# Ranks counted while tokens are routed, and one shared PSUM bank instead of two in the attention

### Which function is being tuned?

```python
def _ffn(hidden_states, ...):                 # I = 512, E = 32 experts
    x = hidden_states.reshape(-1, h)
    shared_out = (silu(x @ shared_gate_w) * (x @ shared_up_w)) @ shared_down_w
    logits = x @ gate_w
    topk_ids = jnp.argmax(logits, axis=-1)
    scores = sigmoid(jnp.max(logits, axis=-1))[:, None]
    order = jnp.argsort(topk_ids)             # tokens grouped by expert
    sorted_x = (x * scores)[order]
    g = ragged_dot(sorted_x, routed_gate_w, tokens_per_expert)
    u = ragged_dot(sorted_x, routed_up_w, tokens_per_expert)
    d = ragged_dot(silu(g) * u, routed_down_w, tokens_per_expert)
    return shared_out + d[jnp.argsort(order)]

def _attn(x, ...):                            # 16 heads of 16, |q - k| <= 128
    q, k, v = split(x @ w_in.T + b_in)
    return x + softmax(where(allowed, q @ k.T * scale, NEG)) @ v @ w_out.T + b_out

x = x + 0.5 * _ffn(_layernorm(x))
x = x + _attn(_layernorm(x))
x = x + 0.5 * _ffn(_layernorm(x))
```

### What does the change do?

In the FFN: GpSimd keeps running sums of the one-hot tiles (`add_up`); TensorE makes each chunk's ranks from them with two matmuls in the other half of a logits bank (`count`), VectorE picks the token's own rank (`rank`). The normalization itself moves from GpSimd to VectorE (`scale`). `places` goes; what is left of it is done in `shared_ffn`, in slots of its first chunks. The clearing of the grouped rows is spread as 3 parts a group from the first group on, instead of 4 parts ahead and 2 a group. In the attention psT gets three banks and psM one; the table of jobs is laid out anew, with one "b" job a step; and the maxima of the next batch's first quad are stored before one of its loads.

```diff
...
-        PER_GROUP = s.PARTS // lead
+        PER_GROUP = (s.PARTS + lead - 1) // lead
...
-                def scale(i, k):
-                    u, n, un = seq(i, k), side(i, k), side(i, k, RING)
-                    pool.wait_ge(vare_ok, u + 1)
-                    pool.tensor_tensor(rstd[n][:], vare[n][:], neg_half[:], ALU.pow).then_inc(rstd_ok, 1)
-                    pool.wait_ge(rstd_ok, u + 1)
-                    if positive(uses(i, k)):
-                        pool.wait_ge(xn_out[n], 16 * uses(i, k))
-                        pool.wait_ge(t_ok, u - 1)
-                    hold(pool, pool_passed)
+                def root(i, k):
+                    u = side(i, k)
+                    pool.wait_ge(vare_ok, seq(i, k) + 1)
+                    pool.tensor_tensor(rstd[u][:], vare[u][:], neg_half[:], ALU.pow).then_inc(rstd_ok, 1)
+                def add_up(i, k):
+                    pool.wait_ge(oh_ok, seq(i, k) + 1)
                     for j in range(J):
-                        last = pool.tensor_scalar(xn[n][:, j, :], x[un][:, j, :], mv[n][:, j, 0:1], rstd[n][:, j:j + 1],
-                                                  ALU.subtract, ALU.mult)
-                    last.then_inc(xn_ok, 1)
+                        at = J * seq(i, k) + j
+                        pool.wait_ge(sums_ok, at + 1)
+                        pool.tensor_tensor(sums[:, ds(at + 1, 1), :], sums[:, ds(at, 1), :],
+                                           onehot[:, ds(chunk_of(i, k) * J + j, 1), :], ALU.add).then_inc(sums_ok, 1)
...
+                def scale(i, k):
+                    n, u, un = seq(i, k), side(i, k), side(i, k, RING)
+                    dve.wait_ge(rstd_ok, n + 1)
+                    if positive(uses(i, k)):
+                        dve.wait_ge(xn_out[u], 16 * uses(i, k))
+                        dve.wait_ge(t_ok, n - 1)
+                    for j in range(J):
+                        last = dve.tensor_scalar(xn[u][:, j, :], x[un][:, j, :], mv[u][:, j, 0:1], rstd[u][:, j:j + 1],
+                                                 ALU.subtract, ALU.mult)
+                    last.then_inc(xn_ok, 1)
+                def rank(i, k, bank):
+                    n, c = seq(i, k), chunk_of(i, k)
+                    dve.wait_ge(rank_ps, n + 1)
+                    dve.tensor_tensor(hit[bank][:], psO[bank][:, J * E:2 * J * E].rearrange("p (j e) -> p j e", j=J),
+                                      onehot[:, ds(c * J, J), :], ALU.mult).then_inc(hit_ok, 1)
+                    dve.wait_ge(hit_ok, n + 1)
+                    dve.tensor_reduce(ranks[:, ds(c * J, J)], hit[bank][:], AX.X, ALU.add).then_inc(ranked, 1)
...
                         dve.tensor_tensor(h[m % 2][:], act_g[m % 2][:], psU[m % 2][:], ALU.mult).then_inc(h_ok, 1)
+                        at = at_slot(i, m - 4)
+                        if at:
+                            rank(*at, m % 2)
                         at = at_slot(i, m - 2)
                         if at:
-                            route(*at)
...
                                           ALU.subtract).then_inc(hlo_ok, 1)
+                        at = at_slot(i, m + 1)
+                        if at:
+                            scale(*at)
                         at = at_slot(i, m + 2)
                         if at:
                             norm(*at)
...
+                def count(i, k, bank, beside):
+                    n = seq(i, k)
+                    if not beside:
+                        bank_free(bank)
+                        former[bank] = []
+                    pe.wait_ge(sums_ok, J * n + J)
+                    out = psO[bank][:, J * E:2 * J * E].rearrange("p (j e) -> p j e", j=J)
+                    pe.matmul(out, ones_bf[:], sums[:, ds(J * n, J), :], start=True, stop=False)
+                    pe.matmul(out, upper_bf[:], onehot[:, ds(chunk_of(i, k) * J, J), :], start=False,
+                              stop=True).then_inc(rank_ps, 1)
+                    former[bank] = former[bank] + [(hit_ok, n + 1)]
...
-def places(nc, s, tag, onehot, top_logit, score, place, tile_run, run_expert, run_end, more_quads, ones_bf, upper_bf, ident):
...
+                def first_places():
+                    dve.wait_ge(made, 3)
+                    dve.wait_ge(total_ps, 1)
+                    step(dve.tensor_scalar(n_i[:], total, float(P - 1), None, ALU.add))
+                    step(dve.tensor_scalar(t_i[:], n_i[:], 7, None, ALU.arith_shift_right))
+                    step(dve.tensor_copy(t_e[:], t_i[:]))
+                    step(dve.tensor_tensor_scan(cum[:], t_e[:], zero[:].broadcast_to([P, E]), 0.0, ALU.add, ALU.add))
+                    step(dve.tensor_tensor(tiles_ahead[:], cum[:], t_e[:], ALU.subtract))
+                    step(dve.tensor_scalar(start_of[:], tiles_ahead[:], float(P), None, ALU.mult))
+                def places(n):
+                    ts, u = slice(n * PART, (n + 1) * PART), n % 2
+                    step(dve.tensor_tensor(starts[u][:], tokens.onehot[:, ts, :], start_of[:].unsqueeze(1).broadcast_to([P, PART, E]),
+                                           ALU.mult))
+                    step(dve.tensor_reduce(start[u][:], starts[u][:], AX.X, ALU.add))
+                    dve.tensor_tensor(place[:, ts], tokens.ranks[:, ts], start[u][:], ALU.add).then_inc(place_ok, 1)
...
+                def place_slot(c, m):
+                    if c < 2 and (c, m) != (0, 0):
+                        places(KI * c + m)
+                    elif (c, m) == (2, 0):
+                        ranks_of_experts()
+                    elif (c, m) == (2, 2):
+                        own_of_experts()
+                    elif (c, m) == (3, 0):
+                        flags_of_tiles()
+                    elif (c, m) == (3, 2):
+                        counts_of_quads()
+                    elif (c, m) == (3, 3):
+                        tables()
...
+                if scatter:
+                    first_places()
+                    places(0)
                 lo_of(0, 0)
                 if scatter:
...
-        S_BANKS, T_BANKS = 3, 2
+        S_BANKS, T_BANKS, M_BANKS = 3, 3, 1
         psT = [ps(f"psT{v}", [P, 512]) for v in range(T_BANKS)]
         psS = [ps(f"psS{v}", [P, 512]) for v in range(S_BANKS)]
         psC = ps("psC", [P, 512])
-        psM = [ps(f"psM{v}", [P, 512]) for v in range(2)]
+        psM = [ps(f"psM{v}", [P, 512]) for v in range(M_BANKS)]
...
-        SLOTS = [(0, "a", "m", 1, 0), (0, "b", "x", 0, 1), (0, "b", "x", 1, 1), (1, "b", "c", 3, -1),
-                 (2, "b", "p", 0, 1), (3, "b", "p", 1, 1),
-                 (4, "a", "m", 2, 0), (4, "b", "t", 0, -1), (4, "b", "t", 1, -1), (5, "b", "c", 0, 0),
-                 (6, "b", "o", 0, -1), (7, "b", "o", 1, -1),
-                 (8, "a", "m", 3, 0), (8, "b", "p", 2, 1), (9, "b", "c", 1, 0), (10, "b", "p", 3, 1),
-                 (11, "b", "v", 0, 1), (12, "a", "m", 0, 1), (13, "b", "c", 2, 0), (14, "b", "v", 1, 1)]
+        SLOTS = [(0, "a", "m", 1, 0), (0, "b", "x", 0, 1), (1, "b", "x", 1, 1), (2, "b", "p", 0, 1), (3, "b", "p", 1, 1),
+                 (4, "a", "m", 2, 0), (4, "b", "c", 3, -1), (5, "b", "t", 0, -1), (6, "b", "t", 1, -1), (7, "b", "o", 0, -1),
+                 (8, "a", "m", 3, 0), (8, "b", "o", 1, -1), (9, "b", "c", 0, 0), (10, "b", "p", 2, 1), (11, "b", "p", 3, 1),
+                 (12, "a", "m", 0, 1), (12, "b", "c", 1, 0), (13, "b", "v", 0, 1), (14, "b", "v", 1, 1), (15, "b", "c", 2, 0)]
+        LAST_BANK = (len(SLOTS) - 1) % 1
         AHEAD = [("x", 0), ("x", 1), ("p", 0), ("p", 1), ("p", 2), ("p", 3), ("v", 0), ("v", 1)]
...
+                        maxima_in(b + 1, 0)
                         spread(b + 1, 2)
-                        maxima_in(b + 1, 0)
...
-                            jobs_at(st - 1, "b")
+                            if st > 0:
+                                jobs_at(st - 1, "b")
+                            elif positive(b):
+                                job("c", 2, b - 1, LAST_BANK, 1 - v)
```

More of the change, by code:

```diff
@@ L8 @@
 from contextlib import ExitStack
+from dataclasses import dataclass
 import concourse.bass as bass
@@ L48, in __init__ @@
         self.HD = self.D // self.H
+@dataclass
+class Tokens:
+    onehot: object
+    top_logit: object
+    ranks: object
+    sums: object
+    tile_run: object
+    run_expert: object
+    run_end: object
+    more_quads: object
 def ds(start, size):
@@ L105, in lead_ffn @@
         J, KD, D, KI, I, CH, E = s.J, s.KD, s.D, s.KI, s.I, s.CH, s.E
-        assert per * lead == s.NCH and per in (2, 4) and lead % 2 == 0 and lead >= 8
+        onehot, top_logit, ranks, sums = tokens.onehot, tokens.top_logit, tokens.ranks, tokens.sums
+        assert per * lead == s.NCH and per == KI and lead % 2 == 0 and lead >= 8
         RING = 4
         LAST = lead - 1
-        PER_GROUP = s.PARTS // lead
+        PER_GROUP = (s.PARTS + lead - 1) // lead
+        assert PER_GROUP * (lead - 4) <= s.PARTS
         DOWN_AT = {1: (0, 1), 2: (2, 3)}
```

(122 more changed lines are left out.)

240 lines of the change are left out of this document (69 added, 171 removed).

### Where does the old version spend its time?

How to read it: one execution, slowest core, us unless ns; L and a number is a source line. 1 busy time by engine, 2 the same in 40 slices (tenths; PEclk the granted TensorE clock), 3 DMA queues, 4 the chain that set the end, 5 groups by cost and what they waited for, 6 DMA issues and landing times. The chain is left out here.

```text
span 4878.0 us, 100485 instructions
## 1 busy us (share of the span) xinstructions
PE 4442.2 (91%) x27994; PEld 3573.9 (73%) x27997; DVE 2716.9 (56%) x8171; ACT 2084.5 (43%) x4288; POOL 2548.3 (52%) x2445
## 2 busy tenths in 40 slices
PE   7959997999996999999999999997959799999998
PEld 6848886888885666666666666666848688888777
DVE  5654442333334777877777777775654333333355
ACT  2325532333332555555555555562325333333322
POOL 7925403455553445544554555547926545644355
PEclk9979998999997999999999999998979899999999
DMA  7737623333333445545554545434527533333277
GB/s 253 239 119 229 202 89 109 118 120 129 125 122 94 143 148 151 151 138 153 145 154 135 156 146 150 147 108 156 173 78 254 179 118 118 131 126 122 72 239 226
DMA packets 531008, 727.69 MB, mean 149 GB/s; under 512 B 43600, under 2 KB 390224, under 8 KB 530768
## 3 DMA queue, kind: packets, MB, share of 16 engines
q1 hardware_dynamic: 478544, 557.25, 37.4%
q0 software_dynamic: 52224, 167.82, 10.3%
HBM read 430.77 MB, written 292.03 MB: 148 GB/s over the span
## 5 line engine op out<-in xcount | busy, mean ns | idle before, releaser
L1998 DVE CUSTOM_DVE_ANT_0 at_masked<-at_psS,at_beyond 128x256 f32<-128x256 f32 (+1 forms) x2048 | 909.2, 485 | 312.2 <-PE at_psS L2119 282.3
L1879 ACT ACTIVATE at_probT<-at_psT 128x384 f32<-128x384 f32 x1024 | 454.4, 491 | 259.1 <-PE at_psT L2137 257.0
L1876 ACT ACTIVATE at_probT<-at_psT 128x512 f32<-128x512 f32 x512 | 305.8, 598 | 448.8 <-PE at_psT L2134 448.8
L2119 PE MATMUL at_psS<-at_k_st,at_q_st 96*128 96x256 f32 (+1 forms) x2048 | 484.2, 319 | 7.1 <-DMA at_q_st<-stack_d 5.3
L1806 POOL TENSOR_SCALAR_AFFINE_SELECT at_probT<-at_probT 128x512 f32<-128x512 f32 x384 | 245.3, 639 | 465.0 <-ACT at_probT L1879 367.9
L2119 PEld LDWEIGHTS at_psS<-at_k_st,at_q_st 96*128 96x128 f32 x2048 | 390.3, 195 | 46.0 <-DVE at_nmax L1998 12.8
L2137 PE MATMUL at_psT<-at_q_st,at_k_st 98*128 98x384 f32 x1024 | 388.9, 381 | 8.0 <-ACT at_probT L1879 4.8
L2149 PE MATMUL at_psC<-at_probT,at_v_col 128*32 128x256 f32 (+1 forms) x4096 | 386.7, 449 | 5.5 <-POOL at_probT L1810 1.7
L1810 POOL TENSOR_SCALAR_AFFINE_SELECT at_probT<-at_probT 128x512 f32<-128x512 f32 x384 | 243.6, 634 | 237.4 <-ACT at_probT L1876 237.4
L2137 PEld LDWEIGHTS at_psT<-at_q_st,at_k_st 98*128 98x128 f32 x1024 | 203.2, 199 | 81.3 <-ACT at_probT L1879 67.0
L2134 PE MATMUL at_psT<-at_q_st,at_k_st 98*128 98x512 f32 x512 | 244.7, 479 | 12.7 <-DMA at_q_st<-at_mT_lo 11.6
(11 more groups left out here) (429 smaller groups left out, 14031.1 us busy)
## 6 DMA issues: line engine op xcount, KB each, us to landing
stack_d<-at_pr_hi SPq DMA_DIRECT2D x128, 512.0 KB, 2.8
at_k_st<-stack_d SPq DMA_DIRECT2D x128, 384.0 KB, 4.3
at_q_st<-stack_d SPq DMA_DIRECT2D x256, 192.0 KB, 4.8
stack_d<-at_pr_lo SPq DMA_DIRECT2D x128, 256.0 KB, 3.1
grouped_d<-zeros SPq DMA_DIRECT2D x20, 1024.0 KB, 7.7
f2e_x<-grouped_d SPq DMA_DIRECT2D x148, 128.0 KB, 2.1
routed_d<-f2e_o SPq DMA_DIRECT2D x148, 128.0 KB, 1.7
f1e_x<-grouped_d SPq DMA_DIRECT2D x144, 128.0 KB, 2.1
```

The costliest lines, as they stand in the source:

```text
L1876: act.activation(probT[t][:, 2 * i:2 * i + 2, 0:2 * P], bank[:].rearrange("p (h q) -> p h q", h=2), ACT.Exp).then_inc(ex_ok, 1)
L1879: act.activation(probT[t][:, i, :], bank[:, 0:3 * P], ACT.Exp).then_inc(ex_ok, 1)
L1998: last = dve.tensor_tensor_reduce(masked[(S_AT[t] + i) % S_BANKS][:, n * 2 * P:n * 2 * P + w].rearrange("p (a c) -> p a c", c=P), psS[(S_A ...
L2119: last = pe.matmul(psS[(S_AT[t] + i) % S_BANKS][:, n * 2 * P:n * 2 * P + w], q_st[g][0:ROWS, head, t * P:(t + 1) * P], k_st[g][0:ROWS, hea ...
```

### How fast was the old version?

| | us |
|---|---|
| median of 3 runs | 4886.31 |
| the profiled execution, its own time | 4879.54 |
| its span | 4878.0 |
| PE busy | 4442.2 (91%) |
| DVE busy | 2716.9 (56%) |
| ACT busy | 2084.5 (43%) |
| POOL busy | 2548.3 (52%) |
| attention, by its tiles' instructions | about 1556 to 3305 |
| 122 to 244 us (routing): PE / DVE / POOL busy, of 122 | 116.4 / 80.0 / 117.9 |
| 244 to 366 us (holds f1's placement): PE busy, granted clock | 67.9, 0.73 |
| 1830 to 3500 us (mostly attention): PE / DVE / ACT busy, of 1670 | 1546.6 / 1262.5 / 882.7 |

### Faster or slower?

Run time went up by 6.9%.

| | before | after |
|---|---|---|
| median, us | 4886.63 (4 runs) | 5226.37 (4 runs, 5219.91 to 5233.31) |
| ratio, 95% interval | 1 | 1.0695 (1.0675 to 1.0714) |
| span of the profiled execution, us | 4878.0 | 5231.7 |

A forecast was written before the change was run, and what follows sets the result against it. The prediction took the serial placement stage to be on the path and attention to be set by TensorE's order. Placement, routing and attention gains summed as 4886 - 94 - 10 - 10 = 4772 us, range 4700 to 4840 us.

The forecast's parts named there:

- The placement: FFN, between routing and shared stage: the serial stage of about 47 us leaves the path in both FFNs, 94 us gained.
- The routing stage: FFN routing: normalization moves from GpSimd (1220 ns an instruction) to VectorE (408 ns), 10 us gained over both FFNs.
- The caution that VectorE comes close to full: FFN routing: VectorE gains 6.5 us a group plus ranks in groups of some 30 us, so part of the gain is lost.
- The exp banks: Attention: TensorE waited visibly 2.5 us in 1170 us for exp, so a third bank removes little visible waiting.
- The single bank: Attention: waits up to 5.4 us a batch nearly cancel against no step having three jobs; 10 us gained over 32 batches.
- the rival that named the single bank: Attention: one bank costs TensorE 4 us a batch net, 128 us, ending near 4910 us; slower by over 0.2% given 0.06.

### Why was the prediction wrong?

The forecast was 4772 us (4700 to 4840 us); the kernel takes 5226 us. In the traces the FFN part is 72 us shorter, not 104 us, and the attention 426 us longer, where 10 us less was forecast. The table of the attention puts two sorts of jobs between the score matmuls: m, the transpose of the row maxima, in the middle of a step, and all others, here the b jobs, at its end. The main cause of the loss is there: **with one bank for all jobs, TensorE stands in front of a job until ScalarE and VectorE have read the job before it out of that bank, and the score matmuls behind it in its program stand with it.** With the new job table on two job banks, and a piece of GpSimd's work (the residual, below) a step later, the kernel took 4842.7 us; the same kernel with one job bank and three exp banks took 5138.1 us: 295 us for giving up the bank (247 us, 5226.4 against 4979.3, with that work where the change has it). The second cause is a collision that the new table makes with GpSimd's order: 137 us with two job banks, 88 us with one. Bank by bank, from the kernel with only the FFN part changed:

| kernel | us | step |
|---|---|---|
| before (three measurements) | 4878.9 to 4888.9 | |
| FFN part alone | 4824.9 | -54 |
| + new table, residual a step later, two job banks | 4842.7 | +18 |
| + residual back in step 8, as in the change | 4979.3 | +137 |
| + all jobs but m in one bank, m in the other | 5064.1 | +85 |
| + m in that bank too (one bank unused) | 5234.6 | +170 |
| + the free bank to exp: the whole change | 5226.4 | -8 |

Not all rows were timed on one chip. By the ratios to the kernel before on the same chip the steps are -53, +7, +143, +86, +173 and -17 us.

**The placement: right.** It was said that the serial placement stage of 47 us would leave the path in each FFN, 94 us in all, because the little that remains hides behind the first loads and transposes. From the last token transpose of the routing stage to the first gate matmul it took 74.4 us before and 27.3 us after in the first FFN, 74.3 and 25.7 us in the second: 47.1 + 48.6 = 95.7 us. Between that matmul and the attention the first FFN then took 5.7 us longer than before, which the forecast did not have.

**The routing stage: wrong, in sign.** It was said that handing the normalization to VectorE would bring 10 us over both FFNs. VectorE did the work in 405 ns an instruction where GpSimd took 1220 ns, but of TensorE's waits for it before (34.9 us in the first FFN) 15.1 us were one wait, and only 5.3 us fell between 130 and 270 us. In the first FFN the stage's last token transpose moved by 0.7 us, 275.6 to 274.9; in the second, first to last transpose took 263.2 us instead of 247.4 us, with VectorE busy 220.4 us of 264 after 157.9 us of 248 before. Without the one long wait at its start, TensorE's waits for normalized tokens in that stage fell from 11.8 to 7.4 us, but new ones came: 6.7 us for GpSimd's running sums and 6.4 us for VectorE's at_top (0.2 us before). The chain of a chunk now goes VectorE, GpSimd (the root), VectorE, and GpSimd stood 145.6 us in front of the roots for VectorE's variance, 6.8 us before. The caution that VectorE comes close to full was right and priced too low. Which of these made the 15.8 us was not tested.

**The exp banks: right.** It was read from TensorE's 2.5 us of waits in 1170 us that a third exp bank brings little. It brings 8 us of 5234 us, 17 us by the ratios, or nothing.

**The single bank: the step that failed.** It was said that the job behind each maxima transpose waits for mT_lo, the small subtraction that empties m's bank, at 1.4 us a time up to 4 x 1.4 = 5.4 us a batch, and that this nearly cancels against steps with fewer jobs: 10 us gained. The wrong job was looked at. The job behind m waits hardly at all (8.6 us for mT_lo in 20 batches); m itself waits. The table has a b job at the end of the step before each of them: 15 before 0, 3 before 4, 7 before 8, 11 before 12. With two banks they alternated. In one bank m has to wait until ScalarE and VectorE have read that b job, and in their programs both take it up only after the first half of the next step's exps and maxima. The changed kernel, timeline of all engines around step 12 (start us, us, engine, line, operation, idle before and what ended it):

```profile
2406.42 0.39 PE L2106 MATMUL at_psM<-at_xT_hi,at_w_lo 128*128 128x512 f32 x1
...
2407.10 0.87 ACT L1923 ACTIVATE at_probT<-at_psT 128x384 f32<-128x384 f32 x2 [1.88 <-PE at_psT L2185]
2407.33 0.64 PE L2197 MATMUL at_psC<-at_probT,at_v_col 128*32 128x256 f32 x8
...
2407.79 0.42 DVE L2042 CUSTOM_DVE_ANT_0 at_masked<-at_psS,at_beyond 128x256 f32<-128x256 f32 x1
2407.86 0.69 ACT L1906 ACTIVATE at_pr_hi<-at_psM,at_bqk 128x512 fp32r<-128x512 f32 x1
...
2408.59 0.75 DVE L2010 SCALAR_TENSOR_TENSOR at_pr_lo<-at_psM,at_bqk,at_pr_hi 128x512 fp32r<-128x512 f32 x1 [0.36 <-ACT at_pr_hi L1906]
...
2409.47 0.33 PE L2116 MATMUL at_psM<-ident,at_nmax 128*128 128x128 f32 x1 [1.50 <-DVE at_pr_lo L2010]
```

The projection's last matmul starts at 2406.42 us; ScalarE comes to it at 2407.86 us, behind two exps, VectorE at 2408.59 us, and the transpose can start at 2409.47 us, with TensorE idle for 1.50 us. The score matmul behind it starts at 2409.55 us. These waits were 121.5 us in 20 batches, 6.1 us a batch; moving only m to another bank took 170 us away (5234.6 to 5064.1 us). That 5.4 us a batch lies near 6.1 us is luck: it was worked out from another wait, which stood once a batch in the step with three jobs. And nothing cancelled: the rival that named the single bank put its net price at 4 us a batch, 128 us, where 295 us were measured.

**The collision with GpSimd: not seen.** In step 8 GpSimd begins the next batch's residual (the sum that the output job adds to its product), and first waits for both output jobs of the batch before. The old table had them in steps 6 and 7, the new one has them in 7 and 8, so GpSimd stands until VectorE reaches the second one in step 9, and the masks on the exp's results, which are behind it in GpSimd's program, come late. GpSimd and TensorE in the changed kernel, timelines, same columns:

```profile
2460.55 0.73 POOL L1840 TENSOR_TENSOR at_res<-at_x,at_xn 128x256 f32<-128x256 f32 x1 [7.87 <-DVE at_o L2021]
...
2463.31 0.63 POOL L1854 TENSOR_SCALAR_AFFINE_SELECT at_probT<-at_probT 128x512 f32<-128x512 f32 x1
```

```profile
2464.00 1.51 PE L2197 MATMUL at_psC<-at_probT,at_v_col 128*32 128x384 f32 x8 [2.23 <-POOL at_probT L1854]
...
2467.10 0.63 PE L2106 MATMUL at_psM<-at_xT_lo,at_w_hi 128*128 128x512 f32 x1
...
2470.30 0.85 PE L2197 MATMUL at_psC<-at_probT,at_v_col 128*32 128x384 f32 x8
...
2472.70 0.40 PE L2106 MATMUL at_psM<-at_xT_hi,at_w_lo 128*128 128x512 f32 x1
```

GpSimd stood 7.87 us, TensorE 2.23 us behind it. With the residual a step later GpSimd stood 2.0 us a batch for the output job instead of 7.9, TensorE's wait for the mask was gone, and the kernel took 88 us less (137 us with two job banks).

**The clock: left out of the sum.** The last fence shows another part of the price. After the gap eight psC matmuls take 1.51 us and a 512-column matmul 0.63 us, the 1.2 GHz level (granted clock 0.50 from 2464 to 2470 us); from 2470.30 us on they take 0.85 and 0.40 us, the 2.4 GHz level. But the same gap one batch earlier cost nothing of the clock:

```profile
2399.75 0.85 PE L2197 MATMUL at_psC<-at_probT,at_v_col 128*32 128x384 f32 x8 [2.24 <-POOL at_probT L1854]
```

Of the 20 gaps of this kind in 1900 to 3238 us, every second one, 10 in all, is followed by the slow level; the clock also falls elsewhere, as to 0.60 in 2443 to 2447 us, behind a wait of 1.50 us. Over the 20 batches the granted clock fell from 0.99 to 0.91, and TensorE was busy 119.4 us longer with the same matmuls, 6.0 of the 13.9 us a batch; about 87 of these 119 us are the clock, if busy time goes with it (an estimate from the two rows). So in this stage a wait cost more than its length: the whole loss is 13.9 us a batch at 7.9 us of added idle time, 1.8 times, and the waits for the mask, 32 x 2.2 = 70 us with one job bank and 32 x 2.5 = 80 us with two, were worth 88 and 137 us when they were taken away, 1.3 and 1.7 times. The Trainium skill, page "TensorE: Matmul & The Clock Gate", section "A second HAM failure mode: psum-queue depth-cycling", tells of a kernel in which short idle times of TensorE between groups of matmuls, while it cycles through PSUM banks, make the clock swing between its two levels, and the loss is in throughput. This case's trace agrees, with a granted clock of 0.91 after 0.99.

**What stays open.** The attention of before took 17 us longer in the trace of the kernel with only the FFN part than in that of the kernel before, with the same code. Why the clock falls after one gap and not after the next of the same length is open too. And the 85 us for the b jobs in one bank were measured as a whole, not job by job; a table that gives m a place with no b job in the step before it was not tried.

### What carries over to other kernels?

When buffers of a shared kind are cut to one, look at the instruction that comes next into the buffer in program order, and at when the readers of the one before it come to it in their own order: the distance between these two, not the reader's duration, is the wait. Before a buffer is handed to another use, read how long that use waits for want of it (here 2.3 us in 1060), and what the use that gives it up would wait without it. When jobs are moved in a table, check every engine that waits for them for what stands behind that wait in its queue: here the output jobs moved by one step, and that cost 88 to 137 us through an engine that neither writes nor reads their bank.

### What did the runs show of the hardware that was not expected?

- A gap of 2.23 us on TensorE was followed by about 6 us of matmuls at the 1.2 GHz level (0.63 us for 512 columns, then 0.40 us), but only in every second batch: after the other ten of 20 such gaps the matmuls ran at the 2.4 GHz level at once.
- GpSimd took 1220 ns for a subtract-and-multiply of 128x256 float32 for which VectorE took 405 ns.
- A VectorE product of 128x128 with both operands in SBUF, which takes 0.29 us at its median, took 1.65 us while GpSimd ran a 2.38 us subtraction of 128x1024 beside it, and ended 0.15 us after it. A VectorE instruction that reads one operand from PSUM, begun at 3801.05 us under the same subtraction, took 0.29 us. Of 30 such products in the second FFN's routing stage 12 took 1.63 to 1.86 us, of those in the kernel before 3 took 1.89 us or more:

```profile
3800.49 2.38 POOL L367 TENSOR_TENSOR f2r_xT_lo<-f2r_xT,f2r_xT_hi 128x1024 fp32r<-128x1024 f32 x1
3801.37 1.65 DVE L496 TENSOR_TENSOR f2r_cand<-f2r_at_top,f2r_from_e 128x128 f32<-128x128 f32 x1
```
